# Attention tiles on other projection banks, two turned tiles in the other order, and a first q tile by halves

**Trace summary.** One profiled execution on the slowest core, in us unless ns is written; L12 is line 12 of the kernel. 1 busy time (PEld: TensorE's weight loads), 2 busy tenths in 40 slices (PEclk: granted clock), 3 DMA queues, 4 the chain that ended last, 5 costly groups with the idle time before them and its releaser, 6 DMA issues. The chain is left out here.

```text
span 1131.4 us, 25575 instructions
## 1 busy us (share of the span) xinstructions
PE 1054.6 (93%) x8756; PEld 977.4 (86%) x8757; DVE 610.4 (54%) x1660; ACT 524.3 (46%) x1277; POOL 419.8 (37%) x505
## 2 busy tenths in 40 slices
PE   5994999999999999999998899999999999998998
PEld 5993888888788888888887799999999999998898
DVE  3664666767686776767767653323323323423464
ACT  3542545444544444444444454445444544544252
POOL 2000232344352524334252325153646065063882
PEclk9996999999999999999998899999999999999999
DMA  9517990001000100000011414313331321311653
GB/s 189 123 35 241 353 346 28 29 20 37 15 14 27 27 27 23 31 14 14 31 26 55 156 55 140 121 42 116 118 114 46 121 98 60 113 45 43 163 144 104
DMA packets 81568, 99.01 MB, mean 88 GB/s; under 512 B 29968, under 2 KB 64496, under 8 KB 81520
## 3 DMA queue, kind: packets, MB, share of 16 engines
q1 hardware_dynamic: 57648, 58.87, 17.2%
q0 software_dynamic: 18176, 29.12, 8.8%
q10 hardware_dynamic: 5696, 10.39, 2.6%
HBM read 50.48 MB, written 47.74 MB: 87 GB/s over the span
## 5 line engine op out<-in xcount | busy, mean ns | idle before, releaser
L1218 POOL TENSOR_TENSOR prob<-prob,rc 93x372 f32<-93x372 f32 x128 | 102.9, 804 | 317.5 <-DVE rc L1113 316.9
L852 PE MATMUL pj_ps<-xg,wA 128*128 128x372 f32 x768 | 154.3, 348 | 7.8 <-DVE xg L696 5.0
L1701 DVE TENSOR_TENSOR act_s<-dn_ps,act_s 128x256 fp32r<-128x256 f32 x112 | 47.6, 425 | 205.5 <-ACT act_s L1580 205.5
L852 PEld LDWEIGHTS pj_ps<-xg,wA 128*128 128x128 f32 x768 | 130.2, 191 | 18.0 <-DVE xg L696 4.9
L840 PE MATMUL pj_ps<-wB,xg 128*93 128x512 f32 x384 | 102.6, 403 | 0.0
L1009 ACT ACTIVATE probT<-t_ps 93x372 f32<-93x372 f32 x128 | 60.6, 474 | 89.6 <-PE t_ps L873 88.3
L1476 PE MATMUL up_ps<-rx,wB 128*128 128x256 f32 x720 | 89.1, 281 | 4.5 <-ACT act_s L1580 2.8
L1476 PEld LDWEIGHTS up_ps<-rx,wB 128*128 128x128 f32 x720 | 85.6, 188 | 6.9 <-ACT act_s L1580 3.6
L1117 DVE TENSOR_TENSOR oT<-o_ps,oT 128x372 fp32r<-128x372 f32 x64 | 34.8, 543 | 105.2 <-ACT oT L1014 104.1
L1490 PE MATMUL dn_ps<-wB,act_s 128*128 128x256 f32 x720 | 88.3, 282 | 0.0
L1490 PEld LDWEIGHTS dn_ps<-wB,act_s 128*128 128x128 f32 x720 | 85.7, 188 | 0.0
(11 more groups left out here) (175 smaller groups left out, 2078.8 us busy)
## 6 DMA issues: line engine op xcount, KB each, us to landing
slots<-zeros SPq DMA_DIRECT2D x8, 3072.0 KB, 23.5
rows_in<-slots SPq DMA_DIRECT2D x29, 256.0 KB, 2.6
raw<-in_L_ffn_routed_up POOLq DMA_DIRECT2D x7, 1024.0 KB, 5.4
raw<-in_L_ffn_routed_down POOLq DMA_DIRECT2D x7, 1024.0 KB, 8.4
slots<-rows_out ACTq DMA_DIRECT2D x28, 256.0 KB, 2.0
ln_out<-split SPq DMA_DIRECT2D x8, 744.0 KB
frames<-in_x SPq DMA_DIRECT2D x8, 400.0 KB
raw_w<-in_L_attn_kernel SPq DMA_DIRECT2D x6, 512.0 KB, 5.6
```

The source lines that it names most:

```text
L852: ins = pe.matmul(pj_ps[:, t, 0:N], wA[:, wp, at:at + P], xg[:, dp, m, :], start=(k == 0), stop=(k == 5))
L1218: pool.tensor_tensor(p, p, rc[:, u % 2, :].unsqueeze(2).broadcast_to([TP, 4, SL]), ALU.mult).then_inc(scaled, 1)
L1701: dve.tensor_tensor(act_s[:, LO, f, 0:ET], act_ps[f % 2], act_s[:, HI, f, 0:ET], ALU.subtract).then_inc(ract_lo, 1)
```

**Timings so far.**

- median of 3 runs: 1132.03 us (1131.85 to 1132.82)
- the profiled execution: 1133.0 us, span in the profile 1131.4 us
- TensorE (PE) busy: 1054.6 us, 93% of the span
- VectorE (DVE) busy: 610.4 us, 54%
- ScalarE (ACT) busy: 524.3 us, 46%
- GpSimd (POOL) busy: 419.8 us, 37%
- q, k matmuls (L852): 154.3 us, 768 of them
- v matmuls (L840): 102.6 us, 384 of them
- granted TensorE clock: 0.98 on the mean

**Computes.**

```python
h = tok(x)                                    # window of 8 frames, two relu layers, batch norm
q, k, v = (einsum("bsm,hmd->bhsd", layernorm(h), kernel[i]) for i in range(3))
attn = softmax(einsum("bhsd,bhtd->bhst", q, k) * scale)
h = h + einsum("bsf,fm->bsm", heads_joined(einsum("bhst,bhtd->bhsd", attn, v)), WO[0])
z = layernorm(h)
probs = softmax(z @ router_w)                 # 8 experts, the best 2 of each row
h = h + shared_expert(z) + sum_of_gated_routed_experts(z) + z
```

**Patch.** Tile "p11" (the second half of the turned rows) moves from bank 0 to bank 1, and "rank" from bank 1 to bank 0, with the waits that follow them. The second layer norm's tiles keep their banks but are turned, rounded and handed back in the order "z21", "z20" in place of "z20", "z21". Tile "q0" no longer waits for "z11" before its first matmul: it waits only ahead of its second half of three matmuls, the ones that read the columns from z11.

```diff
--- before.py
+++ after.py
@@ -542,7 +542,7 @@
             def bank_of(tile):
                 if tile[0] in "vz":
                     return int(tile[2]) % 2
-                return 1 if tile[0] == "k" or tile == "rank" else 0
+                return 1 if tile[0] == "k" or tile == "p11" else 0
 
             SERIES = {"start": ["p10", "p11", "z10", "z11", "q0", "k0"], "drain": ["z20", "z21", "logits", "rank"]}
             SERIES.update({kind: tiles(kind) for kind in ("first", "middle", "last")})
@@ -584,8 +584,8 @@
                 for c in range(lo, hi):
                     for m in range(MC):
                         at = (c - lo) * HD + m * P
-                        ins = pe.transpose(pj_ps[0:R, 0, at:at + P], hs[:, m, c * R:(c + 1) * R], ident[:, :])
-                ins.then_inc(filled[0], 1)
+                        ins = pe.transpose(pj_ps[0:R, r, at:at + P], hs[:, m, c * R:(c + 1) * R], ident[:, :])
+                ins.then_inc(filled[r], 1)
 
             def back_tile(pe, g, i, m, n, x):
 
@@ -612,19 +612,19 @@
 
                 pe.wait_ge(masks_done, n + 1)
                 begin(pe, g, "rank")
-                to = pj_ps[0:R, 1, 0:(C + 1) * E]
+                to = pj_ps[0:R, 0, 0:(C + 1) * E]
                 pe.matmul(to, before_w[:, :], both[:, :, :].rearrange("p c e -> p (c e)"), start=True, stop=False)
                 for k in range(1, C + 1):
                     ins = pe.matmul(to[:, k * E:(C + 1) * E], ones_w[:, :],
                                     both[:, 0:C + 1 - k, :].rearrange("p c e -> p (c e)"), start=False, stop=(k == C))
-                ins.then_inc(filled[1], 1)
+                ins.then_inc(filled[0], 1)
 
             def take_rows(act, g, r, n):
 
-                act.wait_ge(filled[0], number(g, "p1%d" % r))
+                act.wait_ge(filled[r], number(g, "p1%d" % r))
                 act.sem_inc(turned_there, 1)
                 lo, hi = HALVES[r]
-                act.activation(h_rows(n, lo * HD, hi * HD), pj_ps[0:R, 0, 0:(hi - lo) * HD], ACT.Copy).then_inc(taken[0], 1)
+                act.activation(h_rows(n, lo * HD, hi * HD), pj_ps[0:R, r, 0:(hi - lo) * HD], ACT.Copy).then_inc(taken[r], 1)
 
             def hi(act, g, i, m, n):
 
@@ -633,7 +633,7 @@
                     for b in range(2):
                         if m == 0 and not (isinstance(g, int) and g < 0):
                             act.wait_ge(filled[b], number(g, "v1%d" % (2 + b)))
-                elif m == 0 and not (isinstance(n, int) and n == 0):
+                elif m == 1 and not (isinstance(n, int) and n == 0):
                     act.wait_ge(stored, n * 16)
                     act.wait_ge(filled[0], number(g, "logits", back=1))
                 to = (xg, split2)[i]
@@ -653,7 +653,7 @@
                         dve.wait_ge(h_added, n + 1)
                         dve.sem_inc(sums_there, 1)
                     if i == 0 and c in (0, 2):
-                        dve.wait_ge(taken[0], number(g, "p1%d" % (c // 2)))
+                        dve.wait_ge(taken[c // 2], number(g, "p1%d" % (c // 2)))
                         dve.sem_inc(rows_there, 1)
                     ins = dve.bn_stats(row_st[i][:, c, :], h_chunk(n, c))
                 ins.then_inc(ln[i]["chain"], 1)
@@ -682,7 +682,8 @@
                 dve.wait_ge(ln[i]["chain"], n * LN_STEPS + LN_STEPS)
                 if to is x_rows and not (isinstance(n, int) and n == 0):
                     dve.wait_ge(scattered, n * (2 * C * 16))
-                    dve.wait_ge(filled[1], number(g, "z21", back=1))
+                    for m in range(MC):
+                        dve.wait_ge(filled[m], number(g, "z2%d" % m, back=1))
                     dve.sem_inc(rows_free, 1)
                 for c in range(C):
                     ins = dve.tensor_scalar(to[:, c, :], h_chunk(n, c), row_mv[i][:, c, 0:1], row_r[i][:, c:c + 1],
@@ -691,7 +692,7 @@
 
             def lo(dve, g, i, m, n):
 
-                dve.wait_ge(ln[i]["hi"], n * MC + (m + 1))
+                dve.wait_ge(ln[i]["hi"], n * MC + (m + 1, 2 - m)[i])
                 to, z = (xg, split2)[i], pj_ps[:, m, 0:N]
                 dve.tensor_tensor(to[:, LO, m, :], z, to[:, HI, m, :], ALU.subtract).then_inc(taken[m], 1)
 
@@ -767,11 +768,11 @@
                     dve.tensor_copy(slot_now[:, :, :], slot_f[:, :, :]).then_inc(slots_set, 1)
 
             def take_ranks(dve, g, n):
-                dve.wait_ge(filled[1], number(g, "rank"))
-                route(dve, n, "rank", pj_ps[0:R, 1, 0:(C + 1) * E])
+                dve.wait_ge(filled[0], number(g, "rank"))
+                route(dve, n, "rank", pj_ps[0:R, 0, 0:(C + 1) * E])
                 dve.wait_ge(r_chain, n * R_STEPS + 10)
-                dve.tensor_tensor(next_row[:, :], next_row[:, :], pj_ps[0:R, 1, C * E:(C + 1) * E], ALU.add
-                                  ).then_inc(taken[1], 1)
+                dve.tensor_tensor(next_row[:, :], next_row[:, :], pj_ps[0:R, 0, C * E:(C + 1) * E], ALU.add
+                                  ).then_inc(taken[0], 1)
 
             def take_logits(dve, g, n):
                 dve.wait_ge(filled[0], number(g, "logits"))
@@ -847,6 +848,8 @@
                     begin(pe, g, tile)
                     k = 0
                     for m in range(MC):
+                        if tile == "q0" and m == 1:
+                            pe.wait_ge(taken[1], number(g, "z11"))
                         for wp, dp in PASSES:
                             at = m * 2048 + t * 1024 + j * P
                             ins = pe.matmul(pj_ps[:, t, 0:N], wA[:, wp, at:at + P], xg[:, dp, m, :],
@@ -918,7 +921,6 @@
                         if s == 10 and behind:
                             logits_tile(pe, g, g - 1)
                         if s == 14 and ahead:
-                            pe.wait_ge(taken[1], number(g, "z11"))
                             qk_tile(g, "q0")
                         if s in V:
                             v_tile(g, V[s])
@@ -933,8 +935,8 @@
                         if s in (1, 2) and ahead:
                             rows_tile(pe, g, s - 1, g + 1)
                         if s == 9 and behind:
+                            back_tile(pe, g, 1, 1, g - 1, x_rows)
                             back_tile(pe, g, 1, 0, g - 1, x_rows)
-                            back_tile(pe, g, 1, 1, g - 1, x_rows)
                         if s == 13 and ahead:
                             back_tile(pe, g, 0, 0, g + 1, z_rows)
                             back_tile(pe, g, 0, 1, g + 1, z_rows)
@@ -951,7 +953,6 @@
                     pe.wait_ge(rw_lo, 1)
                     pe.wait_ge(ring_zero, 1)
                     pe.wait_ge(tri_set, 2)
-                    pe.wait_ge(taken[1], number(-1, "z11"))
                     qk_tile(-1, "q0")
                     qk_tile(-1, "k0")
 
@@ -992,7 +993,7 @@
 
                 def normalise_batch(n):
                     if not (isinstance(n, int) and n == 0):
-                        act.wait_ge(filled[0], number(n - 1, "p11", back=1))
+                        act.wait_ge(filled[1], number(n - 1, "p11", back=1))
                     for m in range(MC):
                         ins = act.activation(hs[:, m, :], hidden(n, m), ACT.Identity,
                                              bias=bn_shift[:, m:m + 1], scale=bn_scale[:, m:m + 1])
@@ -1032,8 +1033,8 @@
                         if s in (1, 2) and ahead:
                             take_rows(act, g, s - 1, g + 1)
                         if s == 9 and behind:
+                            hi(act, g, 1, 1, g - 1)
                             hi(act, g, 1, 0, g - 1)
-                            hi(act, g, 1, 1, g - 1)
                         if s == 13 and ahead:
                             hi(act, g, 0, 0, g + 1)
                             hi(act, g, 0, 1, g + 1)
@@ -1164,7 +1165,7 @@
                             if s == 8:
                                 normalise(dve, g, 1, g - 1, x_rows)
                             if s == 9:
-                                for m in range(MC):
+                                for m in reversed(range(MC)):
                                     lo(dve, g, 1, m, g - 1)
                             if s == 10:
                                 keep(dve, g - 1, x_rows)
@@ -1494,8 +1495,8 @@
 
 
                 up(wA, 0, range(0, 5))
+                back_tile(pe, LG, 1, 1, LN, z_rows)
                 back_tile(pe, LG, 1, 0, LN, z_rows)
-                back_tile(pe, LG, 1, 1, LN, z_rows)
                 up(wA, 0, range(5, 7))
                 logits_tile(pe, LG, LN)
                 up(wA, 0, range(7, FC))
@@ -1506,7 +1507,7 @@
                 down(wA, 1)
                 up(wA, 2)
                 down(wA, 2, range(0, 2))
-                pe.wait_ge(taken[0], number(LG, "logits"))
+                pe.wait_ge(taken[0], number(LG, "rank"))
                 turn_rows(0)
                 down(wA, 2, range(2, C))
                 pe.wait_ge(x_lo, 1)
@@ -1550,8 +1551,8 @@
```

(4 more changed lines are left out.)

**Predicted.** TensorE was taken to bound the attention stage; 2.3 - 1.2 + 3.0 + 0.5 + 1.1 = 5.7 us gained, less 0.7 us for the softmax chain, gave a forecast of 1127.0 us, range 1124.8 to 1129.9.

**After the run.** The edit saved 0.54% of the run time.

The kernel takes 1126.85 us (median of 7 runs, 1125.29 to 1128.26) where the kernel before, run on the same chips, takes 1132.82 us (7 runs, 1130.3 to 1135.78). The ratio is 0.9946 with a 95% interval of 0.9931 to 0.9961, so about 6 us faster. The profiled execution has a span of 1125.2 us against 1131.4 us.

What follows compares the result with a forecast made beforehand.

Steps and rivals of the forecast that it cites:

- The p11 bank: Second half of the turned rows: its 0.39 us wait for a v tile goes, 0.33 us gained, times seven, 2.3 us.
- The z order: Turned second-norm tiles: their 0.39 us wait goes, but q6 starts 0.17 us later, times seven, minus 1.2 us.
- the danger that I had named: q6 waits 1 us longer in seven batches, other gains end in GpSimd's wait: about 1135 us; chance of slower 0.03.
- q0 and the ranks: Batch ends: q0's halves keep about 0.1 us, k0's 0.4 us wait for ranks goes; 0.5 us times six, 3.0 us.
- Batch 0: q0's earlier first half in batch 0, which has no routing: 0.5 us gained.
- Ahead of batch 0: Before the first batch: second turned half skips the first copy's wait, 0.6 us; q0 starts earlier, 0.5 us; 1.1 us.
- The 0.7 us taken off: Deduction from the summed gains of 5.7 us, for gains that the softmax chain swallows.

**Why the prediction was right in its sum and wrong in several terms.**

The time forecast was 1127.0 us and 1126.85 us were measured. The terms behind it were much less good; a larger loss and larger gains than expected cancelled, and that the total fits so closely is luck.

**What made the kernel faster.** The measured 6 us are two bank moves and a shorter start, less a loss. Moving the second half of the turned rows (tile p11) to bank 1 took 3.05 us off over batches 1 to 6 (3.06 us with that move alone, and 1128.4 us in place of 1133.24 us). Moving the rank tile to bank 0 took off 3.85 us (3.83 us with that move alone, and 1129.44 us in place of 1133.24 us). Ahead of batch 0 another 2.24 us went in the profiled execution, of which 1.37 us can be put down to the change. The new order of the second norm's tiles cost 3.15 us, of which 0.35 us were won back elsewhere in the batches (alone 3.15 us in the trace, and 1135.81 us in place of 1132.60 us); with the old order put back in the changed kernel it took 1122.9 us.

**The p11 bank: right in mechanism, mis-sized.** I forecast 0.33 us in each of seven batches, 2.3 us. It was 0.49 to 0.59 us in six and a loss of 0.36 us in batch 0, 2.7 us in all. Two things were missed. First, the listed idle time of 0.35 us in a middle batch is counted from the modelled end of the tile ahead. A tile that waits for nothing starts before that end: with the wait gone, p11 started 0.33 us after the start of the 0.49 us long tile ahead of it, where it had been 0.85 us. So the wait cost 0.35 us and 0.16 us of lost overlap. The Trainium skill, "TensorE: Matmul & The Clock Gate", section "Single matmul latency", puts a constant of about 166 ns at full clock on a single bf16 matmul beyond the time of its columns, and its section "Step-by-step: what each phase is for" says that back-to-back matmuls hide the drain; the 0.16 us here, on float32 transposes, agree with that; the same loss ahead of k0, below, was larger, 0.22 us. Second, batch 0 has no values tile between p11 and the v tile that shares its new bank, and that v tile waited 0.77 us for the copy. I had looked at one steady batch and multiplied by the count of the wait.

**The z order: the step that failed.** I said that the wait ahead of the turned second-norm tiles goes, that the subtractions behind them then start about 0.3 us sooner, and that q6 loses 0.17 us net in each of seven batches. The wait did not go: the normalised rows were ready at 398.39 us and the v copy at 398.50 us, so taking away one left the other, and the transposes, the roundings and the subtractions stayed where they were against the tiles around them. All that was left of the change was that q6's bank came back after the second subtraction and not after the first: 0.45 us a batch. I had the rows of VectorE up to 398.39 us before me and read the label of the wait, which names only the last to come. Of the danger that I had named, q6 losing 1 us a batch and the other gains ending in the wait for GpSimd, 0.45 us a batch came true, and only q0's half ended in that wait.

**q0 and the ranks: right in who limits, wrong by how much and for whom.** I forecast 0.5 us a batch, 0.1 of it from the halves. It was 0.56 to 0.68 us, and with the rank tile moved the halves give nothing in these batches: with q0 whole, and both bank moves made, the kernel gained 6.96 us over the batches against 7.00 us with the halves. The transposes behind q0 started 0.15 us after GpSimd's end with and without the change, so the 0.15 us that I had read as room between the two was none. With q0 by halves alone, 0.17 to 0.21 us a batch were gained in another way: k0 waited 0.23 us for the ranks in place of 0.42 us, a gain that is gone once the ranks are on the other bank. The ranks gave 0.64 us where 0.42 us were listed, for the same reason as p11: k0 now overlaps the end of the tile ahead.

**Batch 0: a miscount.** I gave 0.5 us to q0 in batch 0. The wait was listed seven times, and I took batches 0 to 6; it is batches 1 to 6 and the one ahead of batch 0, whose 1.3 us was the longest. In batch 0 q0 had no wait at all before (it started at 160.00 us behind a tile that started at 158.83 us and took 1.33 us), and its gain was at most 0.02 us.

**Ahead of batch 0: right for the two causes named, and a third one added.** I forecast 0.6 us from the turned rows, which no longer wait for the first copy, and 0.5 us from q0, 1.1 us in all. The turned rows came 0.64 us sooner (101.56 to 100.92 us) and q0 a further 0.73 us (104.41 to 103.04 us in all), together 1.37 us. The other 0.88 us come from the 18 matmuls of the first q0 and k0 and the q1 behind them, which took 5.04 us in place of 5.92 us: the granted clock was 0.50 there in both, and reached 1.00 shortly before 107 us in place of shortly after 110 us. I had left the clock out. That this belongs to the change isn't shown. A kernel in which only the z order was changed, and nothing ahead of batch 0, reached its first scores tile 1.09 us sooner than the kernel before, and over the eight profiles these 18 matmuls took 4.57 to 5.92 us, 4.75 us in a kernel with q0 whole and 5.31 us in one with the halves. The same page of the Trainium skill, section "What's actually happening", says that the point of the rise varies from run to run of one kernel, and by that rule the 0.88 us would be partly or wholly chance; the spread over these profiles would fit, but they are of eight different kernels, and no kernel has two traces here.

**The 0.7 us taken off** for gains that the softmax chain (VectorE, ScalarE and GpSimd, whose scaled probabilities TensorE turns) swallows had no counterpart of its own. The chain did take the whole of q0's half, which belongs in the term above.

**What to carry to other kernels.**

Before you count a listed wait as a gain, find when every other thing that the instruction waits for was ready; the list names the last one only, and here a second one came 0.11 us earlier and kept the whole wait. A wait between two TensorE tiles that would otherwise run back to back costs more than its listed idle time, here 0.50 for 0.35 us and 0.64 for 0.42 us: compare start to start. And where two tiles share a bank hand-back order, the one that TensorE needs first must be handed back first.

**What the runs showed of the hardware that was not expected.**

- The granted clock can fall in the midst of a stage in which TensorE is nearly always busy. With q0 by halves alone it fell to 0.50 for over 3 us at the end of two of six like batches of the profiled execution. The steps to the next landmarks there grew by 1.49 and 1.34 us, where the like batches gained about 0.2 us. Idle times of 0.60 and 0.31 us, and of 0.57 and 0.23 us, stood ahead of the falls, but the other four batches had the same 0.57 and 0.23 us, and the kernel before had 0.69 and 0.42 us without a fall: what made the clock fall is open.
- In the first tiles of the attention stage the granted clock rose from 0.50 to 1.00 at anything from about 106 to 111 us in eight profiles, and the same 18 matmuls took 4.57 to 5.92 us. These 1.35 us are as much as the two shorter waits ahead of batch 0 gained together (1.37 us).
